# Layer normalisation of a vision tower: centring by one matrix product, copies and squares from PSUM, groups of 832 tokens

## What was changed

The mean is no longer computed by itself: one product with `center_w` (identity minus 1/128) leaves the centred values in PSUM. ScalarE copies them to SBUF and squares them, both straight from PSUM and both over 832 columns in two banks. A group is now 832 tokens, two pieces of 416 columns for centring and multiplying. The variance goes into two tiles of 64 rows by 208 columns, each written by two accumulating products (`pick_mean` puts the first 208 columns into rows 0 to 31 and the others into rows 32 to 63 of the tile); root and reciprocal are of 128x208. The spread is four products of 64 rows by 208 columns with `pick_spread`. Ten groups are written out with no loop; a small root on ScalarE stands at the start of each normalisation; the order on each engine is newest group first. The constants are built in `fold_first`.

```diff
-def layer_norm(nc, tag, tokens, h, xn, ps, mean_w, spread_w, loads=()):
-    n = 260
+def layer_norm(nc, tag, tokens, h, xn, ps, center_w, pick_mean, pick_spread, loads=()):
+    n = 208
     Q = 4
-    QP = P // Q
+    QP = P // 2
+    half = 2 * n
     groups = tokens // (Q * n)
     assert groups * Q * n == tokens
     ctx, sb, sem = stage_scope(nc)
     with ctx:
-        xc = sb(f"centered_{tag}", [P, 2, Q, n])
-        sq = sb(f"squared_{tag}", [P, 2, Q, n])
+        xc = sb(f"centered_{tag}", [P, 3, 2, half])
+        sq = sb(f"squared_{tag}", [P, 2, 2, half])
         sd = sb(f"deviation_{tag}", [P, 2, n])
         rstd = sb(f"rstd_{tag}", [P, 2, n])
         eps = sb(f"eps_{tag}", [P, 1])
-        eps_set = sem(f"eps_set_{tag}")
-        mean_ps, centered = sem(f"mean_ps_{tag}"), sem(f"centered_{tag}_s")
+        warm = sb(f"warm_{tag}", [P, 1])
+        eps_set, warmed = sem(f"eps_set_{tag}"), sem(f"warmed_{tag}")
+        center_ps, copied = sem(f"center_ps_{tag}"), sem(f"copied_{tag}_s")
         squared, var_ps = sem(f"squared_{tag}_s"), sem(f"var_ps_{tag}")
         sd_done, rstd_done = sem(f"sd_done_{tag}"), sem(f"rstd_done_{tag}")
         spread_ps, normed = sem(f"spread_ps_{tag}"), sem(f"normed_{tag}")
         block = ctx.enter_context(nc.Block())
-        def cols(t, a, i):
-            return t[:, bass.ds(a.index * (Q * n) + i * n, n)]
+        def columns(t, g, k):
+            return t[:, g * Q * n + k * half:g * Q * n + (k + 1) * half]
+        def since(eng, sm, value):
+            if value > 0:
+                eng.wait_ge(sm, value)
         if loads:
             loaded = sem(f"weights_in_{tag}")
@@ -217,87 +223,88 @@
                     sp.dma_start(dst, src).then_inc(loaded, 16)
                 sp.wait_ge(loaded, 16 * len(loads))
-        def since(eng, sm, index, lag):
-            if not (isinstance(index, int) and index < lag):
-                eng.wait_ge(sm, index - lag + 1)
         @block.tensor
         def _(pe):
-            def step(j, at):
-                a = at(2)
-                if a:
-                    pe.wait_ge(rstd_done, a.index + 1)
-                    for i in range(Q):
-                        if i >= 2 or not (isinstance(a.index, int) and a.index < 1):
-                            pe.wait_ge(normed, Q * a.index + i - 1)
-                        rows = slice(i * QP, (i + 1) * QP)
-                        nc.tensor.matmul(ps[:, 6 + i % 2, 0:n], spread_w[rows, :], rstd[rows, a.slot, :],
-                                         start=True, stop=True).then_inc(spread_ps, 1)
-                a = at(1)
-                if a:
-                    pe.wait_ge(squared, a.index + 1)
-                    since(pe, sd_done, a.index, 2)
-                    for i in range(Q):
-                        last = nc.tensor.matmul(ps[i * QP:(i + 1) * QP, 4 + a.slot, 0:n],
-                                                mean_w[:, 0:QP], sq[:, a.slot, i, :],
-                                                start=True, stop=True)
-                    last.then_inc(var_ps, 1)
-                a = at(0)
-                if a:
-                    for i in range(Q):
-                        if not (isinstance(a.index, int) and a.index < 1):
-                            pe.wait_ge(centered, Q * a.index - Q + i + 1)
-                        nc.tensor.matmul(ps[:, i, 0:n], mean_w[:, :], cols(h, a, i),
-                                         start=True, stop=True).then_inc(mean_ps, 1)
-            pipelined(pe, groups, 2, 2, 2, step)
+            def center(g):
+                since(pe, copied, g - 1)
+                since(pe, squared, g - 1)
+                for k in range(2):
+                    last = nc.tensor.matmul(ps[:, g % 2 * 2 + k, 0:half], center_w[:, :], columns(h, g, k),
+                                            start=True, stop=True)
+                last.then_inc(center_ps, 1)
+            def variance(g):
+                pe.wait_ge(squared, g + 1)
+                since(pe, sd_done, g - 1)
+                for b in range(2):
+                    for a in range(2):
+                        last = nc.tensor.matmul(ps[a * QP:(a + 1) * QP, 4 + g % 2, 0:n], pick_mean[:, b, :],
+                                                sq[:, g % 2, a, b * n:(b + 1) * n], start=(b == 0), stop=(b == 1))
+                last.then_inc(var_ps, 1)
+            def spread(g):
+                pe.wait_ge(rstd_done, g + 1)
+                since(pe, normed, 2 * g)
+                for b in range(2):
+                    for a in range(2):
+                        rows = slice(a * QP, (a + 1) * QP)
+                        last = nc.tensor.matmul(ps[:, 6 + a, b * n:(b + 1) * n], pick_spread[rows, b, :],
+                                                rstd[rows, g % 2, :], start=True, stop=True)
+                        if b:
+                            last.then_inc(spread_ps, 1)
+            for g in range(groups + 2):
+                if g < groups:
+                    center(g)
+                if 1 <= g <= groups:
+                    variance(g - 1)
+                if g >= 2:
+                    spread(g - 2)
         @block.scalar
         def _(act):
             act.wait_ge(eps_set, 1)
-            def step(j, at):
-                a = at(1)
-                if a:
-                    act.wait_ge(var_ps, a.index + 1)
-                    since(act, rstd_done, a.index, 2)
-                    nc.scalar.activation(sd[:, a.slot, :], ps[:, 4 + a.slot, 0:n], ACT.Sqrt,
-                                         bias=eps[:, 0:1]).then_inc(sd_done, 1)
-                a = at(0)
-                if a:
-                    act.wait_ge(centered, Q * a.index + Q)
-                    since(act, var_ps, a.index, 2)
-                    nc.scalar.activation(sq[:, a.slot, :, :], xc[:, a.slot, :, :], ACT.Square)\
-                        .then_inc(squared, 1)
-            pipelined(act, groups, 2, 2, 2, step)
+            nc.scalar.activation(warm[:, :], eps[:, :], ACT.Sqrt).then_inc(warmed, 1)
+            def deviation(g):
+                act.wait_ge(var_ps, g + 1)
+                since(act, rstd_done, g - 1)
+                nc.scalar.activation(sd[:, g % 2, :], ps[:, 4 + g % 2, 0:n], ACT.Sqrt, bias=eps[:, 0:1])\
+                    .then_inc(sd_done, 1)
+            for g in range(groups + 1):
+                if g < groups:
+                    act.wait_ge(center_ps, g + 1)
+                    since(act, normed, 2 * g - 4)
+                    two = slice(g % 2 * 2, g % 2 * 2 + 2)
+                    nc.scalar.activation(xc[:, g % 3, :, :], ps[:, two, 0:half], ACT.Copy).then_inc(copied, 1)
+                    since(act, var_ps, g - 1)
+                    nc.scalar.activation(sq[:, g % 2, :, :], ps[:, two, 0:half], ACT.Square).then_inc(squared, 1)
+                if g >= 1:
+                    deviation(g - 1)
+            act.wait_ge(warmed, 1)
         @block.vector
         def _(dve):
             nc.vector.memset(eps[:, :], EPS).then_inc(eps_set, 1)
-            def step(j, at):
-                a = at(2)
-                if a:
-                    for i in range(Q):
-                        dve.wait_ge(spread_ps, Q * a.index + i + 1)
-                        nc.vector.tensor_tensor(cols(xn, a, i), xc[:, a.slot, i, :],
-                                                ps[:, 6 + i % 2, 0:n], ALU.mult).then_inc(normed, 1)
-                a = at(1)
-                if a:
-                    dve.wait_ge(sd_done, a.index + 1)
-                    if not (isinstance(a.index, int) and a.index < 2):
-                        dve.wait_ge(spread_ps, Q * a.index - Q)
-                    nc.vector.reciprocal(rstd[:, a.slot, :], sd[:, a.slot, :]).then_inc(rstd_done, 1)
-                a = at(0)
-                if a:
-                    since(dve, squared, a.index, 2)
-                    if not (isinstance(a.index, int) and a.index < 2):
-                        dve.wait_ge(normed, Q * a.index - Q)
-                    for i in range(Q):
-                        dve.wait_ge(mean_ps, Q * a.index + i + 1)
-                        nc.vector.tensor_tensor(xc[:, a.slot, i, :], cols(h, a, i), ps[:, i, 0:n],
-                                                ALU.subtract).then_inc(centered, 1)
-            pipelined(dve, groups, 2, 2, 2, step)
+            def inverse(g):
+                dve.wait_ge(sd_done, g + 1)
+                since(dve, spread_ps, 2 * g - 2)
+                nc.vector.reciprocal(rstd[:, g % 2, :], sd[:, g % 2, :]).then_inc(rstd_done, 1)
+            def normalise(g):
+                dve.wait_ge(copied, g + 1)
+                for k in range(2):
+                    dve.wait_ge(spread_ps, 2 * g + k + 1)
+                    nc.vector.tensor_tensor(columns(xn, g, k), xc[:, g % 3, k, :], ps[:, 6 + k, 0:half],
+                                            ALU.mult).then_inc(normed, 1)
+            for g in range(groups + 1):
+                if g < groups:
```

(32 more changed lines are left out.)

## The computation

```python
def _layernorm(x, axis=-1, eps=1e-05):
    m = jnp.mean(x, axis=axis, keepdims=True)
    v = jnp.var(x, axis=axis, keepdims=True)
    return (x - m) / jnp.sqrt(v + eps)

h = _L0_tok_ref(x, ...)                            # (128, 65, 128)
h = h + _L0_attn_ref(_layernorm(h, axis=-1), ...)
h = h + _L0_ffn_ref(_layernorm(h, axis=-1), ...)
h = h + _L1_attn_ref(_layernorm(h, axis=-1), ...)
h = h + _L1_ffn_ref(_layernorm(h, axis=-1), ...)
```

## The kernel as it stood

| what | us |
|---|---|
| median of the timed runs | 2296.66 |
| the profiled execution | 2295.27 |
| its span in the profile | 2293.5 |
| normalisation 1, first TensorE product to first work of the next stage | 299.11 to 359.72 (60.6) |
| normalisation 2 | 913.13 to 971.42 (58.3) |
| normalisation 3 | 1199.08 to 1253.98 (54.9) |
| normalisation 4 | 1683.99 to 1745.57 (61.6) |
| one VectorE multiply of 128x260 from PSUM | 0.42 |
| one ScalarE square of 128x1040 from SBUF | 1.07 |
| one ScalarE root of 128x260 from PSUM | 0.48 |

### Its profile

How to read it: one execution, slowest core, us unless ns; L and a number is a source line. 1 busy time by engine, 2 the same in 40 slices (tenths; PEclk the granted TensorE clock), 3 DMA queues, 4 the chain that set the end, 5 groups by cost and what they waited for, 6 DMA issues and landing times. The chain is left out here.

```text
span 2293.5 us, 69970 instructions
## 1 busy us (share of the span) xinstructions
PE 2092.2 (91%) x27103; PEld 1589.8 (69%) x27103; DVE 1215.6 (53%) x3749; ACT 988.4 (43%) x2969; POOL 616.7 (27%) x853
## 2 busy tenths in 40 slices
PE   6999987999898997766997999999978999999999
PEld 2444445676676675465554788888846999999999
DVE  0000056777777775697226455555545555555555
ACT  0000024555555553212432555555524555565555
POOL 0000004777777775010000334343410000000000
PEclk9999978999999999756997999999978999999999
DMA  7776500000000000100000000000000000000000
GB/s 299 292 296 275 229 0 2 4 3 3 3 3 3 3 3 14 70 1 0 0 0 0 2 3 2 2 2 2 2 1 3 8 8 8 8 8 8 7 8 10
DMA packets 22322, 91.72 MB, mean 40 GB/s; under 512 B 5092, under 2 KB 13548, under 8 KB 15596
## 3 DMA queue, kind: packets, MB, share of 16 engines
q1 hardware_dynamic: 20302, 86.00, 9.6%
q10 hardware_dynamic: 1822, 2.68, 0.4%
HBM read 84.41 MB, written 4.26 MB: 39 GB/s over the span
## 5 line engine op out<-in xcount | busy, mean ns | idle before, releaser
L1395 ACT ACTIVATE hidden_m<-ps,s_f_b 128x128 f32<-128x128 f32 x1040 | 296.3, 368 | 224.9 <-PE ps L1338 221.4
L805 PE MATMUL ps<-xn,s_a_wqkv 128*128 128x260 f32 x1024 | 288.7, 406 | 12.7 <-ACT qk_a L551 8.0
L1338 PE MATMUL ps<-xn,s_f_w 128*128 (+1 forms) x2080 | 286.8, 282 | 1.1 <-ACT hidden_m L1395 1.1
L153 PE MATMUL ps<-x_chunk,s_w_tok 128*128 128x512 f32 x576 | 254.1, 600 | 21.5 <-DMA s_cls<-in_cls 21.5
L1474 DVE SCALAR_TENSOR_TENSOR acc_m<-ps,weights_m,acc_m 128x128 f32<-128x128 f32 x520 | 182.3, 351 | 154.1 <-ACT acc_m L1418 105.2
L1338 PEld LDWEIGHTS ps<-xn,s_f_w 128*128 128x128 f32 x2080 | 254.5, 193 | 9.0 <-ACT hidden_m L1395 1.3
L1350 PE MATMUL ps<-s_f_w,hidden_m 128*128 128x128 f32 x2080 | 253.6, 275 | 0.0
L1350 PEld LDWEIGHTS ps<-s_f_w,hidden_m 128*128 128x128 f32 x2080 | 242.6, 192 | 1.6
L153 PEld LDWEIGHTS ps<-x_chunk,s_w_tok 128*128 128x128 f32 x576 | 109.1, 192 | 164.5 <-issue 143.0
L805 PEld LDWEIGHTS ps<-xn,s_a_wqkv 128*128 128x128 f32 x1024 | 175.9, 192 | 56.9 <-ACT qk_a L551 20.5
L1324 POOL COPY xn_tile_m<-xn 128x128 f32 (+1 forms) x65 | 19.1, 293 | 561.4 <-PE ps L1377 494.2
(11 more groups left out here) (193 smaller groups left out, 4297.4 us busy)
## 6 DMA issues: line engine op xcount, KB each, us to landing
x_chunk<-in_x_main SPq DMA_DIRECT2D x48, 1536.0 KB, 9.4
out<-acc_m SPq DMA_DIRECT2D x65, 64.0 KB, 1.5
s_f_w<-in_f_w SPq DMA_DIRECT2D x2, 1024.0 KB
x_chunk<-in_x_tail SPq DMA_DIRECT2D x16, 96.0 KB, 12.4
s_w_tok<-in_w_tok ACTq DMA_DIRECT2D x1, 1216.0 KB, 9.5
s_a_wqkv<-in_a_wqkv ACTq DMA_DIRECT2D x1, 768.0 KB
s_a_wqkv<-in_a_wqkv SPq DMA_DIRECT2D x1, 768.0 KB
s_f_w<-in_f_w SPq DMA_DIRECT2D x2, 256.0 KB
```

The costliest lines, as they stand in the source:

```text
L153: nc.tensor.matmul(ps[:, a.slot, :], w_tok[:, k, :], xb[:, a.slot, k, :], start=(k == 0), stop=False)
L805: nc.tensor.matmul(ps[:, QK_BANK[i], 0:QUAD], w_qkv[:, c * P:(c + 1) * P], xn[:, t.h * QUAD:(t.h + 1) * QUAD], start=True, stop=True).then ...
L1338: last = nc.tensor.matmul(ps[:, b % 2, i * P:i * P + n], w1[:, c * P:(c + 1) * P], xn[:, bass.ds(a.index * n, n)], start=True, stop=True)
L1395: last = nc.scalar.activation(hid[:, a.slot, c, :], ps[:, b % 2, i * P:i * P + n], ACT.Relu, bias=b1[:, c:c + 1])
```

## Forecast, written ahead of the run

It took TensorE, 3.3 us a group at full clock, as the normalisations' limit: period near 3.5 us, four stages 188 us with slow groups against 235. 2297 - 47 gave 2250; it predicted 2248 us, range 2230 to 2272.

## Timing with the edit

New time over old: 0.9848, so faster.

The changed kernel takes 2260.55 us (median of 4 runs, 2257.19 to 2260.83) where the kernel before takes 2295.57 us in the same comparison. The ratio is 0.9848 with a 95% interval of 0.9831 to 0.9864: 35 us, or 1.5%, faster. The forecast was 2248 us.

A forecast was written before the change was run, and what follows sets the result against it.

The forecast's parts named there:

- Direction and range: Whole kernel: 2248 us, range 2230 to 2272; faster by over 0.2% at 0.94, within 0.2% at 0.02, slower at 0.04.
- VectorE's relief: Normalisations: dropping the 1.6 us subtraction and shortening the reciprocal to about 1.43 us leaves VectorE 2.6 us per 832 tokens.
- The reading of the kernel before: Old normalisations: no engine full, 1040 tokens in about 6.8 us, VectorE working 5.1, TensorE and VectorE waiting through two spread banks.
- TensorE as the limit: Changed normalisations: TensorE needs 3.3 us a group at full clock, more than the other engines, so a period near 3.5 us.
- Ten full periods, plus filling, draining and a slow start: Each normalisation: ten groups 35 us, filling and draining some 9, slow start about 3 in three stages; about 46 us.
- allowance for slow groups: Normalisations: one or two slow-clock groups a stage, raising the four stages from 184 to 188 us.
- The clock: TensorE in the changed normalisations: nearly always busy, so its clock was expected to stay up after the first groups.
- The way to slower: Normalisations at clock 0.5 throughout: TensorE over 6 us a group, about 72 a stage, ending near 2345 us; slower: 0.04.
- New constants: Building the constants the change needs: under 1 us added.

## Review

### Why the prediction was right, and where it was wrong

The main cause of the measured 35 us is in the four normalisations, which went from 235.3 to 196.1 us, and more than half of those 39.2 us is what TensorE's low clock had cost the kernel before. There the granted clock was 0.67 to 0.83 in the normalisations, and a group of 1040 tokens took 5.6 to 6.0 us at the full clock and up to 8.0 us otherwise. With the old kernel's spread products alone widened from 32 to 128 rows, the count, columns and waits of its products the same, the clock rose to 0.88 to 0.97, the normalisations fell by 23.0 us and the kernel took 2277.1 instead of 2294.3 us. (That is 17.2 us and not 23.0, as its first attention was 6.9 us longer, a difference whose cause is open.) The changed kernel has the full clock too once its first groups are through (1.00 over seven periods).

The other 16.2 us (212.3 to 196.1) are the difference between that run and the changed kernel. No single run isolates them; in the periods they show as a shorter way per token, 4.46 us for 832 tokens, 5.36 ns each, against 5.81 us on average for 1040, 5.59 ns each, and as shorter first and last periods. Most of it goes with the centring: with that alone put back on VectorE in the changed kernel, the normalisations took 18.7 us more, with the inner periods of both kernels nearly all at the full clock. The two shares, 23.0 and 18.7 us, come from different kernels and need not add up to 39.2.

Point by point:

- **Direction and range.** The forecast of 2248 us, range 2230 to 2272, held: 2260.55 us.
- **VectorE's relief was priced nearly right, and its weight was not.** The parts measured close to the forecast: reciprocal 1.45 us for 1.43, two multiplies 1.02 for 1.17, copy and square 0.86 each for 0.9, root 0.44 for 0.43, variance 0.92 and spread 0.97 for 0.9 each, centring 1.66 for 1.48. But the relief is not what most of the gain comes from: with the subtraction given back to VectorE, and the order, groups and tiles of the changed kernel kept, the kernel took 2279.4 us beside 2298.7 for the kernel before, so half of the gain was still there.
- **The reading of the kernel before was off.** The forecast said that no engine was full there and that VectorE worked 5.1 us a group. VectorE worked 4.7 (37.5 us over eight groups), and in a window of 7.00 us at a granted clock of 0.56 TensorE was busy for 6.40, so the slow groups were near TensorE's limit. (The two windows that it quotes stand the other way round, 0.56 first and then 0.93.)
- **TensorE as the limit, and so a period near 3.5 us: this step failed.** The period is 4.46 us. TensorE works 3.55 us of it. The forecast added up each engine's work and checked the waits of the spread, and it passed over the copy's wait for one of three centred buffers. With both in-order engines that wait closes a loop: copy, square and root on ScalarE, reciprocal and multiply on VectorE, and then the next copy. A fourth buffer, with nothing else changed, gave 3.37 to 3.75 us a period and 2228.8 us for the kernel.
- **Ten full periods, plus filling, draining and a slow start: the count was off the other way.** Between ten reciprocals lie nine periods, and the first and the last are only about 2.4 us, so with four buffers a stage takes 29.7 us from its first to its last reciprocal and not 35. In all it then takes 41.5 us on average, near the forecast period, and not 46. This hid 4.5 of the 7.5 us a stage that the missed loop costs: 46 forecast (47 with its allowance for slow groups), 49.0 measured on average. That the total came out within 13 us of the forecast is in part luck, two errors of opposite sign.
- **The clock.** The forecast expected it to stay up after the first groups, and it did: 1.00 over seven periods of the first stage. Its reason, that TensorE would be nearly always busy, did not hold: TensorE was busy for 77% of an inner period. So this step came true by luck, and no run shows why the clock stayed up. The allowance of one or two slow groups a stage was not needed; the slow start is visible, in the first four centring products that take 5.85 us in the first stage and 3.03 in the third. What the forecast did not do is price the clock in the kernel before. It named the two levels, 2.02 and 3.84 us for the same products, and then sought the gain in VectorE.
- **The way to slower**, a clock of 0.5 throughout, did not occur; the lowest mean of a stage is 0.87. Its price had a slip as well: four stages of 72 us for 235 make 2350 us and not 2345.
- **New constants and the rest of the kernel.** The constants cost nothing that shows: 298.8 us up to the first normalisation where it was 299.1. The attentions took 5.0 us more in the profile, which no term of the forecast had; the first of them spread over 8.5 us in eight profiles without a change to its code, and the cause is open.

What keeps the clock up is settled only in part. Two periods in a row of the kernel before, then one inner period of the changed kernel and one of the changed kernel with its variance in 32-row products (length, busy time of TensorE and the other engines, granted clock):

```profile
948.25:954.07 5.82, 4.46 (x27) 2.64 (x26) 4.49 (x10) 1.55 (x2) 0.00 (x0) 1.00 0.00 0
954.07:960.14 6.07, 4.52 (x24) 2.32 (x23) 4.49 (x10) 1.55 (x2) 0.00 (x0) 0.87 0.00 0
...
318.06:322.51 4.45, 3.41 (x21) 1.84 (x20) 2.38 (x3) 1.94 (x3) 0.00 (x0) 1.00 0.00 0
...
317.62:322.07 4.45, 3.05 (x21) 1.52 (x20) 2.38 (x3) 1.94 (x3) 0.00 (x0) 1.00 0.00 0
```

In the kernel before, TensorE was busy for 77% of a group at the full clock and lost that clock in the next one. The changed kernel, also busy for 77% of an inner period, kept it, and so did the variant that was busy for 69%. An unread product put into the old kernel's waits, which made TensorE busy for 82% of a full-clock group, raised the clock only to 0.80 to 0.90. Wider spread products raised it to 0.88 to 0.97; they use all rows of the array and also run one after the other and no longer in pairs, and the runs do not part these two. Which part of the change raised the clock in the changed kernel is not shown. Neither the centring on TensorE nor the 64-row variance does it alone, for with either put back the clock was still 0.98 over the inner periods. The 64-row spread products, the wider pieces, the order of work and the groups written out were not tried singly. "TensorE: Matmul & The Clock Gate" of the Trainium skill, Part 1, says that the clock gate goes by how busy the engine has been recently, between 1.2 and 2.4 GHz. The two levels agree with the rows; the busy share of the profile does not order these kernels by their clock.

### What to carry to other kernels

Before the parts of a stage are priced, read its granted clock: where the same product shows two durations, the slow ones may be worth more than the work that a change removes. Try zero-padded rows in place of small tiles: here they made the kernel faster, although they took longer by themselves. For a pipeline over in-order engines write down every loop that a buffer count closes, with the instructions that each engine puts between, and compare it with the sum of each engine's work; here one more buffer was worth nearly as much as the whole change.

### What the runs showed of the hardware that was not expected

- Widening a product from 32 to 128 rows with zero weights made a kernel 0.8% faster: the pair went from 0.71 to 1.14 us, and the mean products beside it from an alternation of 2.02 and 3.84 us to a steady 2.02.
- TensorE lost the full clock in a kernel where it was busy for 77% of a full-clock group, and kept it in one where it was busy for 69% of each inner period.
- The first attention took 552.0 to 560.5 us in eight profiles of the same code, a spread of 1.5%. The three variants of the old kernel all had 560.3 to 560.5 us, so it may not be chance. The granted clock does not explain it (1.00 in the stage of 560.5 us, 0.99 in that of 552.0); its cause stays open.
